# A graph kernel's TensorE queue: the order of the column blocks, the places of the late jobs, and the weights matmul put behind the once-tiles

## The chip, the cores and the metric

The kernel runs on one core of one Trainium2 chip. The metric is the time of one execution on the device, in microseconds (us). Its engines are PE (TensorE, matmuls), ACT (ScalarE), DVE (VectorE), POOL (GpSimd) and SP (SyncE, which here only issues transfers). Each works through its own list of instructions in order, and they wait for one another by semaphores.

## What is computed

Two layers over a graph of N = 4096 nodes with D = 128 features; `adj` is a 4096 x 4096 matrix, almost all zeros. Cut to what matters:

```python
h = relu(layernorm(x))
msg = h @ W0 + B0
sens = exp(-(1.0 / adj - 1.0) ** 2 / (2 * 0.5 * 0.5))
x = x + where(adj < 1.0, sens, 0.0) @ msg          # first layer
h = relu(layernorm(x))
A = adj + eye(4096)
d = sum(A, axis=1) ** (-0.5)
x = x + relu((d[:, None] * A * d[None, :]) @ (h @ W1.T))   # second layer
```

The first layer needs a function of every element of `adj`. The second needs row sums of `adj` and, for each block of rows, the product of `adj` with `support` = d * (h @ W1.T), whose rows exist only once the first layer has finished for them.

## The kernel before

**Tiling.** `adj` is cut in 8 x 8 blocks of 512 x 512. A turn g (0 to 7) is one block row, a unit u = 8g + idx (0 to 63) one block. The column block of a unit is `col(u)`, read from the table `ORDER` (L31 to L35). Units are loaded in pairs (`load`, L288) into `raw`, a ring of three.

**A unit.** DVE transposes the block into `kept`, a ring of three (`turn`, L665), and makes `wt`, a ring of five, from it (`cut`, L680). ACT runs over `wt` in four passes: Ln (`log`), Exp (`invert`), Square (`square`), Exp (`weigh`, L565). In turns 0 to 3 DVE takes the square of some units (`quad`, L686: every second unit from turn 1 on), and ACT has three passes there (`weigh`, L562). PE multiplies the result with `msg` and adds it up in `acc0` over the turn (`multiply_weights`, L394), LAG = 2 units behind. In turns 0 to 3 PE also sums the columns of `kept` (`sum_tiles`, L425); from turn 4 on DVE sums the rows (`row_sum`, L673).

**The end of a turn.** When the last weights matmul of turn g is in `acc0`, ACT copies it (`copy_x1t`, L591), PE transposes it (`turn_x1`, L448), DVE adds it to x and takes the moments (`own_rows`, `make_x1`, L748 to L780), PE transposes the result (`turn_hid`, L454), ACT copies that (`copy_hid`, L603), PE multiplies it with W1 (`multiply_support`, L460), and DVE scales it (`make_support`, L791). Then rows g of `support` are ready (semaphore `sup_done`, value g + 1). The row sums come over `turn_sums` (L432, turns 1 to 4) or `sum_quads` (L440, later). All of this is done in turn g + 1, at the steps that `STEPS` (L88) gives for turns before and from turn 5. `copy_x1t` stands on ACT at idx 1 in turns 1 to 4 and idx 2 later, ahead of the weights pass of the unit before.

**The second layer.** Block (g, c) with c < g can be multiplied while it is still in `kept`, as `support` rows c exist (`at_once`; `mix_once`, L407). I call it a once-tile. The others are spilled to DRAM by SP (`store`, L307) and come back later by POOL (L362) into `late`, three slots: a job (r, c), multiplied by `mix_late` (L417). `JOBS` (L64) says at the end of which unit PE does which job; 16 more stand in `TAIL` behind the last unit. A slot of `kept` is used again three units later, and `turn` waits until it is spilled or multiplied. From turn 6 on the once-tiles go to banks 0 and 1, which hold rows 0 and 1 before that, and ACT copies these out first (`evict`, L607; `mix_once` waits for it).

**What sets the order.** The lists on all engines are written out by the loops over u; no scheduler takes part. PE's list of one unit is in the lines L471 to L499. In turn g, before, its first two units do `multiply_weights` first, and the once-tile, if any, behind it.

Of the kernel before, what the change touches and what calls it, by code (L numbers as in the profile page):

```python
# [18 lines left out]
G = 8  # L19
# [5 lines left out]
LAG = 2  # L25
# [1 line left out]
UNITS = 2 * PAIRS  # L27

ORDER = [[0, 1, 2, 3, 4, 5, 6, 7]]  # L31
for turn_row in range(1, G):
    young = turn_row - 1
    others = [c for c in range(G) if c // 2 != young // 2]
    ORDER.append([c for c in others if c > young] + [c for c in others if c < young] + [young ^ 1, young])  # L35


def col(u):

    return ORDER[u // G][u % G]  # L40


def at_once(u):

    return col(u) < u // G
# [12 lines left out]
def once_count(u):  # L58
# [2 lines left out]

JOBS = {15: [(0, 0)], 24: [(0, 1)], 26: [(1, 1)],  # L64
# [4 lines left out]
TAIL = [(2, 6), (3, 6), (4, 6), (5, 6), (6, 6), (0, 5), (0, 6), (1, 6),  # L69
        (2, 7), (3, 7), (4, 7), (5, 7), (6, 7), (7, 7), (0, 7), (1, 7)]  # L70
IN_TURN = [job for u in sorted(JOBS) for job in JOBS[u]]
LOADED = IN_TURN + [job for job in TAIL if job != (G - 1, G - 1)]
# [19 lines left out]
def step_at(g, idx, name):  # L92

    return g >= 1 and idx == STEPS[name][g >= EARLY_TURNS]
# [10 lines left out]
def first_job(u):  # L105

    return sum(len(JOBS[v]) for v in JOBS if v < u)

# [19 lines left out]
def build(nc, x, adj, w0, b0, w1, out):  # L128
# [6 lines left out]
    with ctx:  # L135
# [230 lines left out]
        def _(pe):  # L366
            def turn_h0(c):
                pe.wait_ge(h0_done, c + 1)
                if c >= 1:
                    pe.wait_ge(h0_t_done, c)  # L370
                for a in range(8):
                    last = nc.tensor.transpose(turn_bank[a // 4][:, (a % 4) * P:(a % 4 + 1) * P],
                                               support[:, c * 8 + a, :], ident[:])
                last.then_inc(h0_turned, 1)

            def multiply_msg(c):
                pe.wait_ge(h0_t_done, c + 1)
                if c >= 1:
                    pe.wait_ge(msg_done, c)
                for a in range(8):  # L380
                    src = (hid_t, x1t)[a // 4]
                    last = nc.tensor.matmul(msg_bank[a // 4][:, (a % 4) * P:(a % 4 + 1) * P],
                                            src[:, (a % 4) * P:(a % 4 + 1) * P], w0_sb[:], start=True, stop=True)
                last.then_inc(m_multiplied, 1)

            def multiply_weights(u):
                first, last = u % G == 0, u % G == G - 1
                pe.wait_ge(wt_done, u + 1)
                if u < G and u % 2 == 0:
                    pe.wait_ge(msg_done, u // 2 + 1)  # L390
                if first and u >= G:
                    pe.wait_ge(x1t_copied, u // G)
                for k in range(T):
                    mm = nc.tensor.matmul(acc0[:], msg[:, col(u) * T + k, :], wt[:, u % WTS, k, :],  # L394
                                          start=(first and k == 0), stop=(last and k == T - 1))
                mm.then_inc(acc0_done, 1)

            def mix_once(u):
                g, c = u // G, col(u)
                pe.wait_ge(turned, u + 1)  # L400
                if c == g - 1:
                    pe.wait_ge(sup_done, g)
                first = [v for v in range(g * G, g * G + G) if at_once(v)][0] == u
                if first and g >= 6:
                    pe.wait_ge(evicted, g - 5)
                for k in range(T):
                    mm = nc.tensor.matmul(once_bank[g][:], support[:, c * T + k, :], kept[:, u % KEPT, k, :],  # L407
                                          start=(first and k == 0), stop=False)
                mm.then_inc(once_done, 1)

            def mix_late(j, bank, start, stop):
                r, c = LOADED[j]
                slot = late_slot(j)
                pe.wait_ge(late_loaded[slot], 16 * slot_count(j))
                pe.wait_ge(sup_done, c + 1)
                for k in range(T):
                    mm = nc.tensor.matmul(bank[:], support[:, c * T + k, :], late_tile(slot)[:, k, :],  # L417
                                          start=(start and k == 0), stop=(stop and k == T - 1))
                mm.then_inc(late_done, 1)

            def sum_tiles(u):
                pe.wait_ge(turned, u + 1)
                bank = sum_bank[u // G]
                for k in range(T):
                    mm = nc.tensor.matmul(bank[k * B:(k + 1) * B, :], ones[:], kept[:, u % KEPT, k, :],  # L425
                                          start=(u % G == 0), stop=(u % G == G - 1))
                mm.then_inc(tiles_summed, 1)

            def turn_sums(g):
                pe.wait_ge(sums_copied, g + 1)  # L430
                for a in range(T):
                    mm = nc.tensor.matmul(side[:, a:a + 1], hid_t[:, a * P:(a + 1) * P], thirty_second[:],  # L432
                                          start=True, stop=True)
                mm.then_inc(quads_summed, 1)

            def sum_quads(g):
                pe.wait_ge(summed, C4 * (g + 1 - PE_SUMS))
                if g == PE_SUMS:
                    pe.wait_ge(quads_done, 2)
                nc.tensor.matmul(side[:, 0:T * Q * C4], quad_sum[:].rearrange("p q i -> p (q i)"),  # L440
                                 rowpart[:, g % 2].rearrange("p a q c -> p (a q c)"),
                                 start=True, stop=True).then_inc(quads_summed, 1)

            def turn_x1(g):
                pe.wait_ge(x1t_copied, g + 1)
                pe.wait_ge(rows_owned, g + 1)
                for a in range(T):
                    last = nc.tensor.transpose(side[:, a * P:(a + 1) * P], x1t[:, a * P:(a + 1) * P], ident[:])  # L448
                last.then_inc(x1_turned, 1)

            def turn_hid(g):
                pe.wait_ge(hid_done, g + 1)
                for a in range(T):
                    last = nc.tensor.transpose(side[:, a * P:(a + 1) * P], hid[:, a, :], ident[:])  # L454
                last.then_inc(hid_turned, 1)

            def multiply_support(g):
                pe.wait_ge(hid_t_done, g + 1)
                for a in range(T):
                    mm = nc.tensor.matmul(side[:, a * P:(a + 1) * P], hid_t[:, a * P:(a + 1) * P], w1t[:],  # L460
                                          start=True, stop=True)
                mm.then_inc(sup_multiplied, 1)
# [8 lines left out]
            for u in range(UNITS):  # L471
                g, idx = u // G, u % G
                if g == 0 and idx % 2 == 0:
                    turn_h0(idx // 2)
                    multiply_msg(idx // 2)
                if g > PE_SUMS and step_at(g, idx, "sum_quads"):
                    sum_quads(g - 1)
                if step_at(g, idx, "turn_hid"):
                    turn_hid(g - 1)
                if step_at(g, idx, "multiply_support"):  # L480
                    multiply_support(g - 1)
                if g < PE_SUMS:
                    sum_tiles(u)
                if g >= 1 and idx < LAG:
                    multiply_weights(u - LAG)
                if 1 <= g <= PE_SUMS and step_at(g, idx, "sum_quads"):
                    turn_sums(g - 1)
                if at_once(u) and idx < G - 1 and not (g == 7 and idx == 0):
                    mix_once(u)
                if step_at(g, idx, "turn_x1"):  # L490
                    turn_x1(g - 1)
                if idx >= LAG:
                    multiply_weights(u - LAG)
                for i, (r, c) in enumerate(JOBS.get(u, [])):
                    mix_late(first_job(u) + i, mix[r], r == 0 and c == 0, (r, c) in ((0, 4), (1, 5)))
                if g == 7 and idx == 0:
                    mix_once(u)
                if g >= 1 and idx == G - 1:
                    mix_once(u)  # L499
# [376 lines left out]
```

## Time and profile before

| | before |
|---|---|
| median of three runs | 594.31 us (593.92 to 595.24) |
| the profiled execution, on the device | 593.92 us |
| its span in the profile | 592.1 us |
| PE / DVE / ACT / POOL busy | 528.7 / 472.2 / 462.4 / 41.4 us |
| mean granted clock of TensorE | 0.965 |

A row of the views "in time" gives the start of a group of instructions in us from the start of the span, its length, engine, line, operation, what is written from what, the number of records, and in brackets the idle time before it and who ended that. A 128x512 float32 matmul leaves two records, so "x8" are the four matmuls of one unit. Ends on PE are modelled; the distance of two starts is the better measure. Idle time of an engine that nobody waits for costs nothing.

### The profile page before, as it was taken

The page shows a single profiled execution, that of the slowest core. Times are in us where ns is not written, and L with a number is a line of the kernel's source. Part 1 is how long each engine was busy: PE and PEld are TensorE (multiplying, and loading weights), DVE is VectorE, ACT ScalarE, POOL GpSimd, SP SyncE. Part 2 cuts the span into 40 slices and gives each one's busy share as a digit, 9 for nine tenths or more (in the row PEclk, how much of TensorE's full clock was granted, in tenths as well). Part 3 has the DMA queues.
Part 4 walks back from the last instruction along what each step waited for, and adds up shares of the span by engine and source line. Part 5 has one row for each costly group of instructions (what it writes and reads, how often), then busy time and mean ns, then how long its engine had stood idle before and what let it go on. Part 6 is the DMA issues. An engine that isn't in the chain of part 4 may idle for free.

```text
span 592.1 us, 4974 instructions
## 1 busy us (share of the span) xinstructions
PE 528.7 (89%) x1579; PEld 239.3 (40%) x1579; DVE 472.2 (80%) x552; ACT 462.4 (78%) x305; POOL 41.4 (7%) x68
## 2 busy tenths in 40 slices
PE   2458796979989999999979998989999999999994
PEld 1244433323433444344434444434444444445452
DVE  5899988999899898999999599995999379003156
ACT  2299899999999999998999949999699948900010
POOL 0343300000000000000000000000000000201000
PEclk9759897999999999999979999999999999999998
DMA  6999999999999999979989959994888220399122
GB/s 170 223 234 318 331 330 336 344 326 295 367 323 339 346 344 260 303 232 355 231 192 315 254 163 251 343 261 104 213 213 214 71 71 6 137 424 361 66 71 71
DMA packets 93340, 145.19 MB, mean 245 GB/s; under 512 B 10369, under 2 KB 84354, under 8 KB 84354
## 3 DMA queue, kind: packets, MB, share of 16 engines
q1 hardware_dynamic: 88274, 108.17, 66.8%
q0 software_dynamic: 5040, 36.70, 16.6%
q8 instruction: 12, 0.20, 0.1%
q14 instruction: 14, 0.11, 0.1%
HBM read 106.04 MB, written 38.80 MB: 245 GB/s over the span
## 4 chain that ended last, share of the span: by engine, by line
PE 45%; ACT 23%; DVE 15%; SPq 8%; issue 5%; DMA 3%; DVEq 0%
PE acc L394 17%; PE mix L417 12%; PE mix L407 10%; SPq L296 7%; ACT wt L546 6%; ACT wt L551 6%; DVE kept L665 6%; ACT wt L556 5%; ACT wt L565 5%; DVE wt L680 3%; DVE rowpart L673 2%; DMA adj_t_spill<-kept 2%; PE acc L417 2%; PE mix L425 1%; DVE wt L686 1%
## 5 line engine op out<-in xcount | busy, mean ns | idle before, releaser
L394 PE MATMUL acc<-wt,msg 128*128 128x512 f32 x512 | 238.1, 609 | 15.8 <-ACT wt L565 8.9
L394 PEld LDWEIGHTS acc<-wt,msg 128*128 128x128 f32 x512 | 95.7, 193 | 146.1 <-issue 121.3
L665 DVE STREAM_TRANSPOSE kept<-raw 128x2048 f32<-128x2048 f32 x64 | 147.4, 2304 | 6.9 <-DMA adj_t_spill<-kept 5.1
L680 DVE SCALAR_TENSOR_TENSOR wt<-kept 128x2048 f32<-128x2048 f32 x64 | 146.5, 2288 | 1.7
L546 ACT ACTIVATE wt<-wt 128x2048 f32<-128x2048 f32 x64 | 121.7, 1902 | 19.9 <-DVE wt L680 19.9
L551 ACT ACTIVATE wt<-wt 128x2048 f32<-128x2048 f32 x64 | 121.6, 1900 | 0.5
L407 PE MATMUL mix<-kept,support 128*128 128x512 f32 x224 | 101.2, 595 | 1.7 <-DVE kept L665 1.7
L565 ACT ACTIVATE wt<-wt 128x2048 f32<-128x2048 f32 x50 | 95.0, 1899 | 0.0
L556 ACT ACTIVATE wt<-wt 128x2048 f32<-128x2048 f32 x50 | 94.9, 1897 | 0.0
L417 PE MATMUL mix<-late,support 128*128 128x512 f32 x208 | 93.5, 593 | 1.3 <-DVE support L791 1.3
L673 DVE TENSOR_REDUCE rowpart<-raw 128x16 f32<-128x4096 f32 x16 | 70.1, 4380 | 0.0
L407 PEld LDWEIGHTS mix<-kept,support 128*128 128x128 f32 x224 | 41.8, 190 | 54.4 <-issue 51.6
L417 PEld LDWEIGHTS mix<-late,support 128*128 128x128 f32 x208 | 39.2, 190 | 49.9 <-issue 49.9
L362 POOL DMA_DIRECT2D late<-adj_t_spill x26 | 13.9, 535 | 454.6 <-PE mix L417 375.4
L425 PE MATMUL mix<-kept,ones 128*32 128x512 f32 x256 | 35.1, 621 | 9.4 <-DVE kept L665 9.4
L762 DVE TENSOR_TENSOR x<-side,x 128x512 f32<-128x512 f32 x8 | 5.5, 686 | 43.2 <-PE side L448 43.2
L686 DVE SCALAR_TENSOR_TENSOR wt<-wt 128x2048 f32<-128x2048 f32 x14 | 32.0, 2287 | 7.0 <-ACT wt L551 6.9
L603 ACT COPY hid_t<-side 128x512 f32<-128x512 f32 x8 | 4.6, 574 | 29.5 <-PE side L454 29.5
L649 ACT COPY kept<-mix 128x512 f32<-128x512 f32 x6 | 3.5, 585 | 29.9 <-PE mix L417 26.6
L562 ACT ACTIVATE wt<-wt 128x2048 f32<-128x2048 f32 x14 | 26.5, 1895 | 0.0
L347 POOL TENSOR_SCALAR support<-x,mv 128x128 f32<-128x128 f32 x24 | 21.9, 928 | 40.1 <-DVE mv L705 40.1
L830 DVE TENSOR_TENSOR kept<-mix,support 128x512 f32<-128x512 f32 x6 | 4.1, 689 | 19.2 <-PE mix L508 19.2
(87 smaller groups left out, 254.2 us busy)
## 6 DMA issues: line engine op xcount, KB each, us to landing
raw<-in_adj_dram SPq DMA_DIRECT2D x512, 128.0 KB, 6.3
adj_t_spill<-kept SPq DMA_DIRECT2D x35, 1024.0 KB, 9.8
late<-adj_t_spill POOLq DMA_DIRECT2D x26, 1024.0 KB, 8.4
raw<-adj_t_spill POOLq DMA_DIRECT2D x9, 1024.0 KB, 9.1
x<-in_x_dram SPq DMA_DIRECT2D x32, 64.0 KB, 2.7
out_dram<-kept SPq DMA_DIRECT2D x32, 64.0 KB, 1.8
w_sb<-in_L_gnn_W_dram SPq DMA_DIRECT2D x1, 64.0 KB
late<-in_L_gnn_W_dram SPq DMA_DIRECT2D x1, 64.0 KB
```

What stands on the lines that cost most here:

```text
L296: sp.dma_start(raw[q * B:(q + 1) * B, n % RAW, e:e + 4], adj_parts[g // 2, g % 2, col(2 * n) // 2, q, :, e:e + 4]).then_inc(raw_loaded[n % ...
L394: mm = nc.tensor.matmul(acc0[:], msg[:, col(u) * T + k, :], wt[:, u % WTS, k, :], start=(first and k == 0), stop=(last and k == T - 1))
L407: mm = nc.tensor.matmul(once_bank[g][:], support[:, c * T + k, :], kept[:, u % KEPT, k, :], start=(first and k == 0), stop=False)
L417: mm = nc.tensor.matmul(bank[:], support[:, c * T + k, :], late_tile(slot)[:, k, :], start=(start and k == 0), stop=(stop and k == T - 1))
L425: mm = nc.tensor.matmul(bank[k * B:(k + 1) * B, :], ones[:], kept[:, u % KEPT, k, :], start=(u % G == 0), stop=(u % G == G - 1))
L546: nc.scalar.activation(v, v, ACT.Ln, bias=LN_GUARD).then_inc(ln_done, 1)
L551: nc.scalar.activation(v, v, ACT.Exp, scale=-1.0).then_inc(inv_done, 1)
L556: nc.scalar.activation(v, v, ACT.Square, bias=-1.0).then_inc(square_done, 1)
L565: nc.scalar.activation(v, v, ACT.Exp, scale=-2.0).then_inc(wt_done, 1)
L665: nc.vector.transpose(dst, src).then_inc(turned, 1)
L673: nc.vector.tensor_reduce(dst, src, AX_X, ALU.add).then_inc(summed, 1)
L680: nc.vector.scalar_tensor_tensor(out=wt[:, u % WTS], in0=v, scalar=CUTOFF, in1=v, op0=ALU.is_lt, op1=ALU.mult).then_inc(cut_done, 1)
```

## The change

Three tables and lines change, none of them what is computed.

1. `ORDER`: in turns 3 to 6 the columns before were those above g - 1 first, then those below. Now they are ascending, with the last two as before. So the once-tiles stand at the start of a turn (turns 3 and 4: idx 0 and 1; turns 5 and 6: idx 0 to 3) and the spilled ones behind. Turns 0, 1, 2 and 7 keep their order.
2. `JOBS`: (0,1) and (1,1) go from units 24 and 26 to 22 and 23, (0,2), (1,2), (2,2) from 32, 33, 34 to 30, 31, 33, and (0,3), (1,3), (2,3) from 40, 41, 42 to 38, 39, 41. Turn 2 has two jobs where it had none and turn 5 four where it had six; turns 3 and 4 keep two and three, at other units.
3. PE's list: in the first two units of a turn `multiply_weights` goes behind `mix_once` and `turn_sums`; in turn 6 the first once-tile goes behind the weights and the jobs of its unit, as in turn 7.

```diff
 for turn_row in range(1, G):
     young = turn_row - 1
-    others = [c for c in range(G) if c // 2 != young // 2]
-    ORDER.append([c for c in others if c > young] + [c for c in others if c < young] + [young ^ 1, young])
+    ORDER.append([c for c in range(G) if c // 2 != young // 2] + [young ^ 1, young])
...
-JOBS = {15: [(0, 0)], 24: [(0, 1)], 26: [(1, 1)],
-        32: [(0, 2)], 33: [(1, 2)], 34: [(2, 2)],
-        40: [(0, 3)], 41: [(1, 3)], 42: [(2, 3)], 43: [(3, 3)],
+JOBS = {15: [(0, 0)], 22: [(0, 1)], 23: [(1, 1)],
+        30: [(0, 2)], 31: [(1, 2)], 33: [(2, 2)],
+        38: [(0, 3)], 39: [(1, 3)], 41: [(2, 3)], 43: [(3, 3)],
         46: [(0, 4)], 47: [(1, 4)], 49: [(2, 4)], 51: [(3, 4)], 53: [(4, 4)],
...
                 if g < PE_SUMS:
                     sum_tiles(u)
-                if g >= 1 and idx < LAG:
-                    multiply_weights(u - LAG)
+                if at_once(u) and idx < G - 1 and not (g >= 6 and idx == 0):
+                    mix_once(u)
                 if 1 <= g <= PE_SUMS and step_at(g, idx, "sum_quads"):
                     turn_sums(g - 1)
-                if at_once(u) and idx < G - 1 and not (g == 7 and idx == 0):
-                    mix_once(u)
                 if step_at(g, idx, "turn_x1"):
                     turn_x1(g - 1)
-                if idx >= LAG:
+                if u >= LAG:
                     multiply_weights(u - LAG)
                 for i, (r, c) in enumerate(JOBS.get(u, [])):
                     mix_late(first_job(u) + i, mix[r], r == 0 and c == 0, (r, c) in ((0, 4), (1, 5)))
-                if g == 7 and idx == 0:
+                if g >= 6 and idx == 0:
                     mix_once(u)
```

The changed file is two lines shorter, so its L392, L405, L415, L423 and L430 are L394, L407, L417, L425 and L432 of before.

PE's list before, from the weights of unit 21 (in unit 23) to those of unit 23 (in unit 25). `acc0` takes weights, `mix0` and `mix1` the jobs of rows 0 and 1, `mix2<-kept` the once-tiles of turn 2, `mix3<-kept` those of turn 3, `ones` and `thirty_second` stand for the column sums and turn_sums:

```order
L394 MATMUL acc0<-wt,msg 128x512 x4
L407 MATMUL mix2<-kept,support 128x512 x4
L425 MATMUL mix5<-kept,ones 32x512 x4
L394 MATMUL acc0<-wt,msg 128x512 x4
L417 MATMUL mix0<-late,support 128x512 x4
L425 MATMUL mix5<-kept,ones 32x512 x4
L394 MATMUL acc0<-wt,msg 128x512 x4
L432 MATMUL side<-thirty_second,hid_t 128x1 x4
```

And now, from the same weights of unit 21 to those of unit 23:

```order
L392 MATMUL acc0<-wt,msg 128x512 x4
L415 MATMUL mix1<-late,support 128x512 x4
L405 MATMUL mix2<-kept,support 128x512 x4
L423 MATMUL mix5<-kept,ones 32x512 x4
L405 MATMUL mix3<-kept,support 128x512 x4
L392 MATMUL acc0<-wt,msg 128x512 x4
L423 MATMUL mix5<-kept,ones 32x512 x4
L405 MATMUL mix3<-kept,support 128x512 x4
L430 MATMUL side<-thirty_second,hid_t 128x1 x4
L392 MATMUL acc0<-wt,msg 128x512 x4
```

Between the two weights stood one job and one once-tile; now one job (another), three once-tiles and turn_sums. The job of row 0 has gone to unit 22, ahead of this piece.

The second place is PE's list around turn_hid(4) (L454) and multiply_support(4) (L460), units 44 to 46, before:

```order
L394 MATMUL acc0<-wt,msg 128x512 x4
L454 MATMUL side<-ident,hid 128x128 x4
L407 MATMUL mix5<-kept,support 128x512 x4
L394 MATMUL acc0<-wt,msg 128x512 x4
L460 MATMUL side<-w1t,hid_t 128x128 x4
L394 MATMUL acc0<-wt,msg 128x512 x4
L417 MATMUL mix0<-late,support 128x512 x4
```

and now:

```order
L392 MATMUL acc0<-wt,msg 128x512 x4
L452 MATMUL side<-ident,hid 128x128 x4
L392 MATMUL acc0<-wt,msg 128x512 x4
L458 MATMUL side<-w1t,hid_t 128x128 x4
L392 MATMUL acc0<-wt,msg 128x512 x4
L415 MATMUL mix0<-late,support 128x512 x4
```

Between turn_hid(4) and the weights of unit 44 stood a once-tile, which is now earlier in the turn.

## Rows read from the trace of the kernel before

**Rows 1.** The page: busy us, share of the span and records of each engine.

```profile
PE 528.7 (89%) x1579; PEld 239.3 (40%) x1579; DVE 472.2 (80%) x552; ACT 462.4 (78%) x305; POOL 41.4 (7%) x68
```

**Rows 2.** Stretches: busy us of PE, PEld, DVE, ACT, POOL (records); clock, DMA share, GB/s.

```profile
180.00:240.00 60.00, 59.88 (x200) 24.70 (x199) 53.50 (x48) 57.67 (x36) 1.05 (x2) 1.00 1.07 325
...
300.00:360.00 60.00, 57.17 (x133) 25.52 (x134) 52.43 (x38) 50.32 (x33) 2.11 (x4) 0.94 0.88 237
```

**Rows 3.** Who waited for whom, ACT, 206 to 500 us: sum, times, longest.

```profile
ACT hid_t L603 <- PE side L454: 25.5, 3, 10.9
...
ACT wt L546 <- DVE wt L680: 5.5, 6, 1.6
```

**Rows 4.** Who waited for whom, PE, 180 to 520 us.

```profile
PE acc L394 <- ACT wt L565: 4.1, 3, 3.3
...
PE acc L394 <- ACT x1t L591: 3.1, 2, 2.3
...
PE mix L407 <- DVE kept L665: 1.7, 2, 1.4
...
PE mix L417 <- DVE support L791: 1.3, 1, 1.3
```

**Rows 5.** The chain that ended last, in time: start us, us, what.

```profile
356.29 1.80 ACT wt L546
...
423.93 3.43 PE acc L394 x8
```

**Rows 6.** PE in time, start of turn 3: start, us, what.

```profile
204.71 0.95 PE L432 MATMUL side<-thirty_second,hid_t 128*128 128x1 f32 x8
...
205.59 1.07 PE L425 MATMUL mix<-kept,ones 128*32 128x512 f32 x8
```

**Rows 7.** ACT in time, turns 2 to 4: start, us, what, idle time before.

```profile
150.90 0.58 ACT L591 COPY x1t<-acc 128x512 f32<-128x512 f32 x1 [0.83 <-PE acc L394]
...
204.91 0.58 ACT L591 COPY x1t<-acc 128x512 f32<-128x512 f32 x1 [1.29 <-PE acc L394]
...
231.58 1.89 ACT L565 ACTIVATE wt<-wt 128x2048 f32<-128x2048 f32 x1
...
234.32 1.91 ACT L546 ACTIVATE wt<-wt 128x2048 f32<-128x2048 f32 x1 [0.85 <-DVE wt L680]
...
241.07 1.91 ACT L546 ACTIVATE wt<-wt 128x2048 f32<-128x2048 f32 x1 [1.10 <-DVE wt L680]
...
259.71 0.57 ACT L591 COPY x1t<-acc 128x512 f32<-128x512 f32 x1
```

**Rows 8.** PE in time, turns 4 to 7.

```profile
302.08 6.76 PE L394 MATMUL acc<-wt,msg 128*128 128x512 f32 x8 [3.29 <-ACT wt L565]
...
354.96 0.60 PE L454 MATMUL side<-ident,hid 128*128 128x128 f32 x4
...
368.52 3.67 PE L417 MATMUL mix<-late,support 128*128 128x512 f32 x8 [1.28 <-DVE support L791]
...
398.78 3.67 PE L394 MATMUL acc<-wt,msg 128*128 128x512 f32 x8 [2.33 <-ACT x1t L591]
...
476.38 0.60 PE L448 MATMUL side<-ident,x1t 128*128 128x128 f32 x4
```

**Rows 9.** ACT in time: copy_hid in turns 5 and 6.

```profile
355.59 0.59 ACT L603 COPY hid_t<-side 128x512 f32<-128x512 f32 x1 [9.02 <-PE side L454]
...
420.53 0.59 ACT L603 COPY hid_t<-side 128x512 f32<-128x512 f32 x1 [5.58 <-PE side L454]
```

**Rows 10.** DVE in time: first row of make_x1(4), last of make_support(4).

```profile
341.42 0.69 DVE L762 TENSOR_TENSOR x<-side,x 128x512 f32<-128x512 f32 x1 [7.30 <-PE side L448]
...
367.25 1.13 DVE L791 TENSOR_SCALAR support<-side,scale 128x128 f32<-128x128 f32 x4
```

**Rows 11.** The page, DMA issues: KB each, us from issue to landing.

```profile
adj_t_spill<-kept SPq DMA_DIRECT2D x35, 1024.0 KB, 9.8
...
late<-adj_t_spill POOLq DMA_DIRECT2D x26, 1024.0 KB, 8.4
```

## The prediction, on record before the changed kernel ran

> **What bounds the kernel now.** I read the busy shares, then the stretches, then who waited for whom, then the rows of PE, ACT and DVE in order of time. Time on the device is 593.92 us for the profiled execution, of which 592.1 us are the span. PE is busy for 528.7 us, ACT for 462.4, DVE for 472.2 [rows 1]. So no engine but PE could set the end alone, and PE has 63 us without a matmul. From 180 to 240 us PE has no gap, from 300 to 360 it has 2.8 us of gaps and a lower clock (0.94) [rows 2]. The link between PE and ACT is what matters: ACT waits for PE three times in front of copy_hid, for 25.5 us in sum [rows 3], and PE waits for ACT, DVE or a copy for 4.1 + 3.1 + 1.7 + 1.3 = 10.2 us between 180 and 520 us [rows 4]. The reader is to see that each of these engines works through a fixed order: when ACT stands in front of a copy of PE's result, the weights of the next units, which need nothing of that copy, stand behind it.
>
> **Prices.** Eight matmul records with a moving tile of 512 columns (one unit of L394, L407 or L417) take 3.43 us back to back; one pass of ACT takes 1.80 [rows 5]. In turns 4 to 7 ACT makes four passes a unit, 7.2 us; in turns 1 to 3 every second unit has three, so 6.3 us a unit. PE has 4.4 us a unit to do in turn 3 without a job or a once-tile (weights 3.43, column sums 1.0), less than ACT's 6.3, and more than ACT with two of them. I write W(u) for the weights of unit u on PE, wt(u) for ACT's last pass over them, J(r,c) for a job, once(u) for mix_once.
>
> **Part 1, jobs (0,1) and (1,1) in turn 2, and onces at the start of turn 3.** The counts on PE are unchanged; 3.43 us each, only their places move. PE runs without a gap here, so what goes ahead of W(23) delays it. Ahead of its end now come J(1,1), once(24), once(25) and the four small matmul pairs of turn_sums (0.88 us from 204.71 to the next sum) [rows 6]: 3 x 3.43 + 0.88 = 11.2 us. J(0,1) was ahead of it before too. W(23) ended at 204.7 (where L432 begins). In turn 2 the same swap of turn_sums and W(15) adds 0.9, because ACT already waited for W(15) there (0.83) [rows 7]. So W(23) ends at 216.8. ACT's copy_x1t(2), which came 1.3 us too early at 204.91 [rows 7], now waits some 13 us, and all of ACT behind it is 11.9 us late. DVE's own_rows(2) and make_x1(2) wait likewise. This is the first and largest term.
>
> **Part 2, the rest of turn 3.** PE has in hand J(1,1) and two onces, 10.3 us of work done early, but it can't use that: its next units wait for wt(24), wt(25) and so on from the late ACT. wt(28) was ready at 231.58 + 1.8 = 233.4, ACT without a pause since the copy [rows 7]; now 245.3. PE, with fewer matmuls than ACT has passes, stands for about 7 us in gaps of 0.7 to 2.6. Behind W(28) PE then has nine full items in a row (W28, J02, W29, J12, once31, once32, W30, once33, W31) and 2.2 us of small ones, so W(31) ends at 245.3 + 30.9 + 2.2 = 278.4. ACT comes to copy_x1t(3) at 216.8 + 54.8 - 1.95 = 269.7 (the distance of the two copies before, less the two waits of 0.85 and 1.10 that vanish) [rows 7], and waits another 8.7 us. It was there without a wait at 259.71 before.
>
> **Part 3, turns 4 and 5.** From that copy ACT paces PE: wt(32) at 280.7, wt(37) 5 x 7.2 + 0.7 later, 317.4. PE's wait of 3.29 us before W(37) at 302.08 goes, as does its slow stretch (6.76 us instead of 3.43) [rows 8], since J(0,3) now lies ahead of it; both are in the absolute times that follow. From W(37) PE has eleven full items to turn_x1(4): 317.4 + 37.7 + 0.2 = 355.3, then W(41), J(3,3), W(42): turn_hid(4) at 366.2, against 354.96 [rows 8]. That is 11.2 us late with one once-tile (3.43) more done. ACT, at copy_hid(4) by 361.3, waits 5 us there, where it waited 9.02 [rows 9]: here 4 us come back, not more. Two terms are new behind it. W(44) needs wt(44), 7.2 us after that copy, while PE has only W(43) and 0.9 us ahead of it: a gap of 3.4 us, where 0.2 was. And J(0,4) at unit 46 needs support rows 4, which DVE ends 26.9 us after it starts make_x1(4) (341.42 to 368.38) [rows 10]; it starts after turn_x1(4), at 355.8, and ends at 382.7. PE comes there at 378, so J(0,4) starts at 382.7 instead of 368.52, 14.2 us late.
>
> **Part 4, turn 6 to the end.** PE is back to back: from the end of J(0,4) at 386.1 eleven items to turn_x1(5) at 424.1, three more to turn_hid(5) at 434.9; ACT waits 8 us there instead of 5.58 [rows 9]. In turn 6 PE catches ACT again at once(56), the first write to a bank which ACT must have copied out (evict): ACT is there at 465.4 (29.3 us after log(53)), PE ends W(54) at 464.2, gap 1.2. Then six items and 0.2: turn_x1(6) at 486.0 + 3.6 = 489.6 to 490. It was at 476.38 [rows 8]. From here to the end the two orders are the same but for one exchange without a wait, so the delay stays: **+13.6 us**. 593.92 + 13.6 = 607.5. The median of the three runs is 594.31, 0.4 above the profiled one.
>
> **Costed at nothing.** The first once-tile of turn 6 moves behind the weights and needs evict(0); ACT passes that at 395, PE comes at 398.5. If that cover is gone, 4 us. Spills of turns 3 to 6 go two units later; a spill lands in 9.8 us and a kept slot is used three units on, 18 us or more. Jobs want their tile earlier; a late tile lands in 8.4 us, and three jobs ahead frees its slot, over 17 us [rows 11]. Without that cover one job stands for up to 8.4 us. None of the SP and POOL queues has a new wait, only other counts.
>
> **The clock.** Gaps of 3.29 us before W(37) were followed by matmuls at half rate for 3.3 us more (granted 1.2 instead of 2.4 GHz), a gap of 2.33 us at 398.78 by none [rows 8]. The two gaps in front of W(44) and J(0,4) are such long ones, but the slow W(44) then eats up the wait for J(0,4), so I take 0; the other end is 3.3 us for each of two to three gaps.
>
> **Rivals.**
> (a) *Refill, faster.* Two jobs leave turn 5, where PE has 19 full items against 57.6 us of ACT, for turns 2 to 4. If ACT's later slack (25.5 + 5.5 us of waits [rows 3]) takes up the 11.9 and 8.7 us, then PE decides, and loses its 10.2 us of waits and the 3.3 us of slow clock: between 580.4 and 593.9, at best guess 594 - 6.9 (two jobs) = 587. It decides from the point where ACT's waits sum to less than the 32.3 us (25.5 + 5.5 + 1.3) of before; I count 13 + 8.7 + 5 + 1.3 + 8 + 10.9 = 47. For it speaks only that PE's work is conserved. The Trainium skill, Perfetto Trace Analysis, section Optimization Strategies, asks that the matmul engine be kept as highly used as possible; by that rule the early jobs are a gain and the time would be this rival's. The rows of ACT's waits speak against it.
> (b) *Turn 5 is kinder.* If the gap at W(44) and the wait of J(0,4) do not come (DVE or ACT less late than I count), 3.4 + 4.7 - 1.5 = 6.6 us go: 601.
> (c) *The clock takes its share* at two long gaps: 607.5 + 3.3 to 6.6 = 611 to 614.
> (d) *Nothing*: the moves cancel, 594.
>
> **How the numbers follow.** Forecast 607.5 (604 to 611) 0.60; (b) 0.14; (c) 0.16; (a) 0.06; (d) 0.02; something else that is slower still 0.02. The range for 8 in 10 takes in (b) and most of (c): 600 to 613.5. A difference under 0.2% (1.2 us) can't be told from none. Faster 0.06, same 0.02, slower 0.92.
>
> **What would show it.** In the changed trace: ACT's wait for PE before copy_x1t near 204 us should be about 13 us and the next one about 9; PE gaps of one to three us between 216 and 246; the wait before copy_hid in turn 4's place 5 us; W(44) and J(0,4) preceded by gaps of 3 to 5 us; turn_x1(6) near 490. Wrong I am if the copy near 204 waits under 6 us, or if PE has no gap in turn 3.

## The result: 3.1% slower, and the profile after

The changed kernel takes 613.25 us (612.34 to 613.88, 4 runs), the one before 594.77 us (593.92 to 596.02, 4 runs). The ratio is 1.0308, with a 95% interval of 1.0283 to 1.0333. The profiled execution took 612.8 us, its span is 611.0 us. Of the page, the busy shares and the transpose of DVE (idle time before it and who ended that, last):

```profile
PE 536.8 (88%) x1579; PEld 240.1 (39%) x1579; DVE 472.7 (77%) x552; ACT 462.2 (76%) x305; POOL 41.4 (7%) x68
...
L661 DVE STREAM_TRANSPOSE kept<-raw 128x2048 f32<-128x2048 f32 x64 | 147.5, 2305 | 6.0 <-DMA adj_t_spill<-kept 4.4
```

ACT and DVE are as busy as before [rows 1], and PE is 8 us busier with the same number of records. No work was added, so the time went into waits and into slower matmuls. Who waited for whom on ACT from 140 to 520 us, then on PE from 140 to 530 us (us in total, times, longest):

```profile
ACT x1t L587 <- PE acc L392: 28.9, 4, 13.4
...
ACT hid_t L599 <- PE side L452: 23.1, 3, 9.9
...
ACT wt L542 <- DVE wt L676: 0.8, 2, 0.4
```
```profile
PE acc L392 <- ACT wt L561: 21.4, 11, 4.2
...
PE mix L415 <- DVE support L787: 2.5, 1, 2.5
```

ACT now waits 28.9 us for the last weights of a turn, in front of copy_x1t; from 206 us on it had no such wait before, and its waits for copy_hid and for DVE were those of [rows 3]. PE waits 21.4 us for ACT's weights; 17.9 us of them lie between 180 and 520 us, where it was 4.1 [rows 4]. The two answer each other: where ACT stands in front of a copy of PE's result, PE later stands in front of ACT's passes.

ACT in order of time (start, us, what, idle time before): the two copies of turns 3 and 4, and copy_hid(4). They answer to [rows 7] and [rows 9]. From ACT's lines on the changed file is four lines shorter, so its L542, L561, L587, L599 and L603 are L546, L565, L591, L603 and L607 of before.

```profile
217.37 0.59 ACT L587 COPY x1t<-acc 128x512 f32<-128x512 f32 x1 [13.36 <-PE acc L392]
...
280.85 0.59 ACT L587 COPY x1t<-acc 128x512 f32<-128x512 f32 x1 [10.76 <-PE acc L392]
...
369.44 0.59 ACT L599 COPY hid_t<-side 128x512 f32<-128x512 f32 x1 [5.74 <-PE side L452]
```

PE in order of time: W(26) and W(28) behind the first copy, W(33) and W(35) behind the second, W(37), then turn_x1(4), turn_hid(4), W(44), J(0,4), W(53), the first once-tile of turn 7, turn_x1(6). They answer to [rows 8].

```profile
232.56 3.70 PE L392 MATMUL acc<-wt,msg 128*128 128x512 f32 x8 [2.07 <-ACT wt L561]
...
245.97 5.28 PE L392 MATMUL acc<-wt,msg 128*128 128x512 f32 x8 [2.50 <-ACT wt L561]
...
290.49 5.21 PE L392 MATMUL acc<-wt,msg 128*128 128x512 f32 x8 [2.38 <-ACT wt L561]
...
305.57 3.70 PE L392 MATMUL acc<-wt,msg 128*128 128x512 f32 x8 [3.29 <-ACT wt L561]
...
319.97 3.70 PE L392 MATMUL acc<-wt,msg 128*128 128x512 f32 x8
...
358.06 0.60 PE L446 MATMUL side<-ident,x1t 128*128 128x128 f32 x4
...
368.80 0.60 PE L452 MATMUL side<-ident,hid 128*128 128x128 f32 x4
...
377.88 5.40 PE L392 MATMUL acc<-wt,msg 128*128 128x512 f32 x8 [4.15 <-ACT wt L561]
...
385.81 5.32 PE L415 MATMUL mix<-late,support 128*128 128x512 f32 x8 [2.53 <-DVE support L787]
...
455.98 3.70 PE L392 MATMUL acc<-wt,msg 128*128 128x512 f32 x8 [1.05 <-ACT wt L561]
...
470.94 3.67 PE L405 MATMUL mix<-kept,support 128*128 128x512 f32 x8 [0.96 <-ACT mixed L603]
...
495.27 0.60 PE L446 MATMUL side<-ident,x1t 128*128 128x128 f32 x4
```

From turn_x1(6) to the end of the span it is 611.0 - 495.3 = 115.7 us, and 592.1 - 476.4 = 115.7 before [rows 8]. So the 18.9 us of the difference are made before that, and all but 1.3 us of them after 204 us. Those 1.3 us are there when PE comes to W(20), at 181.79 us instead of 180.48: 0.3 us since copy_x1t(1) came at 151.22 instead of 150.90, and 1.0 us since W(18), behind the same gap, ran slowly in this execution and not in the one before. W(18) after, then before:

```profile
166.41 5.40 PE L392 MATMUL acc<-wt,msg 128*128 128x512 f32 x8 [2.07 <-ACT wt L561]
```
```profile
166.09 3.70 PE L394 MATMUL acc<-wt,msg 128*128 128x512 f32 x8 [2.07 <-ACT wt L565]
```

Busy time by stretches (us, then PE, PEld, DVE, ACT, POOL, the clock, the DMA share and GB/s), from 204 us to turn_x1(6), after and then before:

```profile
204.00:496.00 292.00, 269.00 (x710) 119.46 (x709) 242.11 (x191) 250.42 (x156) 7.39 (x14) 0.98 0.81 221
```
```profile
204.00:477.00 273.00, 263.31 (x702) 118.06 (x701) 241.27 (x190) 251.82 (x156) 7.92 (x15) 0.99 0.87 238
```

PE stands for 292.0 - 269.0 = 23.0 us in the one and for 273.0 - 263.3 = 9.7 us in the other. 13.3 of the 19 us are gaps on PE; the other 5.7 are one more group of column sums (eight records, 1.1 us, since PE entered the stretch 1.3 us further behind) and slower matmuls: the stretch has 564 records of L392, L405 and L415 (of L394, L407 and L417 before) in both, and they are busy for 261.9 us now and 258.2 before.

### The profile page after: what moved, and what is told of

The parts are those of the page before. It is cut to its first block, busy times and chain, and to the rows that moved or that the text cites. A ratio compares the mean times of both kernels' runs of the same rounds, so it can differ in the third digit from the quotient of the medians.

```text
span 611.0 us, 4974 instructions
## 1 busy us (share of the span) xinstructions
PE 536.8 (88%) x1579; PEld 240.1 (39%) x1579; DVE 472.7 (77%) x552; ACT 462.2 (76%) x305; POOL 41.4 (7%) x68
## 4 chain that ended last, share of the span: by engine, by line
PE 51%; ACT 32%; DVE 11%; issue 3%; SPq 2%; DMA 1%; DVEq 0%
PE acc L392 18%; PE mix L405 14%; PE mix L415 13%; ACT wt L542 8%; ACT wt L547 8%; ACT wt L561 7%; ACT wt L552 6%; DVE kept L661 3%; DVE wt L676 3%; ACT wt L558 2%; PE acc L415 2%; PE mix L423 1%; PE side L415 1%; SPq L294 1%; DVE bn L697 1%
## 5 line engine op out<-in xcount | busy, mean ns | idle before, releaser
L392 PE MATMUL acc<-wt,msg 128*128 128x512 f32 x512 | 243.8, 621 | 30.8 <-ACT wt L561 26.8
L392 PEld LDWEIGHTS acc<-wt,msg 128*128 128x128 f32 x512 | 97.2, 197 | 162.8 <-issue 115.9
L542 ACT ACTIVATE wt<-wt 128x2048 f32<-128x2048 f32 x64 | 121.7, 1902 | 13.6 <-DVE wt L676 13.6
L405 PE MATMUL mix<-kept,support 128*128 128x512 f32 x224 | 100.9, 595 | 1.0 <-ACT mixed L603 1.0
L415 PE MATMUL mix<-late,support 128*128 128x512 f32 x208 | 95.1, 601 | 2.5 <-DVE support L787 2.5
L561 ACT ACTIVATE wt<-wt 128x2048 f32<-128x2048 f32 x50 | 95.0, 1901 | 0.0
L405 PEld LDWEIGHTS mix<-kept,support 128*128 128x128 f32 x224 | 41.8, 190 | 53.5 <-issue 53.5
L415 PEld LDWEIGHTS mix<-late,support 128*128 128x128 f32 x208 | 39.9, 193 | 52.6 <-issue 52.6
L423 PE MATMUL mix<-kept,ones 128*32 128x512 f32 x256 | 36.5, 644 | 6.8 <-DVE kept L661 6.7
L682 DVE SCALAR_TENSOR_TENSOR wt<-wt 128x2048 f32<-128x2048 f32 x14 | 32.0, 2289 | 12.0 <-ACT wt L547 11.9
L587 ACT COPY x1t<-acc 128x512 f32<-128x512 f32 x8 | 4.7, 582 | 39.8 <-PE acc L392 39.8
L599 ACT COPY hid_t<-side 128x512 f32<-128x512 f32 x8 | 4.6, 574 | 27.1 <-PE side L452 27.1
```

The source lines that it names most:

```text
L542: nc.scalar.activation(v, v, ACT.Ln, bias=LN_GUARD).then_inc(ln_done, 1)
L561: nc.scalar.activation(v, v, ACT.Exp, scale=-2.0).then_inc(wt_done, 1)
```

## The experiments

The theory has two engines that wait for each other through a chain that stands at fixed places of their lists: the last weights of a turn, ACT's copy, turn_x1, make_x1, turn_hid, copy_hid. Each run takes one part of the change alone, undoes one, or moves this chain. All of them compute the full result. Kernels that were timed together share their runs of the kernel before: 595.5 us for weights_first, jobs_only, order_only and copy_later, 595.6 us for order_34, order_56, early_turns and early_turns_jobs, 594.9 us for changed_early and job_behind. Ratios are to these.

### Each part by itself

**weights_first**: the new ORDER and JOBS, PE's list within a unit as before.

```diff
                 if g < PE_SUMS:
                     sum_tiles(u)
-                if at_once(u) and idx < G - 1 and not (g >= 6 and idx == 0):
-                    mix_once(u)
+                if g >= 1 and idx < LAG:
+                    multiply_weights(u - LAG)
                 if 1 <= g <= PE_SUMS and step_at(g, idx, "sum_quads"):
                     turn_sums(g - 1)
+                if at_once(u) and idx < G - 1 and not (g == 7 and idx == 0):
+                    mix_once(u)
                 if step_at(g, idx, "turn_x1"):
                     turn_x1(g - 1)
-                if u >= LAG:
+                if idx >= LAG:
                     multiply_weights(u - LAG)
...
-                if g >= 6 and idx == 0:
+                if g == 7 and idx == 0:
                     mix_once(u)
```

> The new ORDER and the new JOBS, PE's list within a unit as before: in the first two units of a turn the weights come ahead of the once-tile and turn_sums. Theory (the wait chain): what PE does ahead of W(23) and W(31) delays ACT's copy of acc0, all ACT passes stand behind that copy, and ACT then paces PE. In the changed kernel the two copies waited 13.4 and 10.8 us. Here one once-tile (3.43 us) and turn_sums (0.9) fall behind W(23), so that copy should wait about 8 us; W(31) should end about 10 us earlier than in the changed kernel (281), near 271. I expect 603 us (600 to 606), about 10 under the changed kernel. Rival A (the early jobs alone cost it): the time stays within 3 us of the changed kernel's 613. Rival B (the slow clock behind long gaps is what costs): 613 less one or two times 1.7 us, 610 to 612.

Measured: 605.95 us (604.83 to 608.31), ratio 1.0168 (1.0134 to 1.0201). ACT in order of time, the two copies of turns 3 and 4:

```profile
213.40 0.59 ACT L590 COPY x1t<-acc 128x512 f32<-128x512 f32 x1 [9.03 <-PE acc L393]
...
272.68 0.59 ACT L590 COPY x1t<-acc 128x512 f32<-128x512 f32 x1 [6.53 <-PE acc L393]
```

The copies wait 9.0 and 6.5 us instead of 13.4 and 10.8, and the time falls by 7.3 us against the changed kernel. Rivals A and B are out. It falls by less than the 10 I had expected: the second copy came at 272.7, near the 271 foreseen, but turn 5 keeps its gaps (4.16 us before W(44), 2.76 before J(0,4)).

**jobs_only**: the kernel before with the new JOBS.

```diff
-JOBS = {15: [(0, 0)], 24: [(0, 1)], 26: [(1, 1)],
-        32: [(0, 2)], 33: [(1, 2)], 34: [(2, 2)],
-        40: [(0, 3)], 41: [(1, 3)], 42: [(2, 3)], 43: [(3, 3)],
+JOBS = {15: [(0, 0)], 22: [(0, 1)], 23: [(1, 1)],
+        30: [(0, 2)], 31: [(1, 2)], 33: [(2, 2)],
+        38: [(0, 3)], 39: [(1, 3)], 41: [(2, 3)], 43: [(3, 3)],
```

> The kernel before with the new JOBS alone. Theory (the wait chain): W(23) ends only one job (3.43 us) later, 208.2 instead of 204.7, so ACT waits about 5 us at its copy instead of 1.3; later ACT waits for DVE (5.5 us in sum before) take that up. The job ahead of W(37) fills the 3.29 us gap there and keeps the clock up (3.3 us more), and turn 5 has two jobs fewer ahead of turn_hid(4), so ACT's wait there shrinks from 9.0 to about 2 us. turn_x1(4) comes near 334 instead of 340.8, and the end with it: 587.5 us (584 to 591), faster than before. Rival A (the early jobs alone cost it, since PE has no gap in turn 2's end): slower than before by 3 to 7 us, 598 to 602.

Measured: 596.23 us (593.37 to 598.84), ratio 1.0002 (0.9977 to 1.0026): no difference. Both sides missed. ACT's copies of turns 3 and 4, then PE at W(39) and at W(40), the weights that wait for copy_x1t(4):

```profile
208.83 0.59 ACT L591 COPY x1t<-acc 128x512 f32<-128x512 f32 x1 [4.65 <-PE acc L394]
...
264.43 0.59 ACT L591 COPY x1t<-acc 128x512 f32<-128x512 f32 x1 [2.85 <-PE acc L394]
```
```profile
320.23 3.70 PE L394 MATMUL acc<-wt,msg 128*128 128x512 f32 x8 [1.00 <-ACT wt L565]
...
333.40 3.67 PE L394 MATMUL acc<-wt,msg 128*128 128x512 f32 x8 [2.60 <-ACT x1t L591]
```

The first copy waits 4.65 us, as the wait chain says, and the gap of 3.29 us before W(37) [rows 8] is down to none there; PE's next gap over 0.3 us, before W(39) at 320.2, is 1.0 us. But what PE wins by that it loses at W(40): ACT, 3 us late from its two copies, makes copy_x1t(4) only at 333, and PE waits for it 2.6 us. turn_x1(4) starts at 340.3 instead of 340.8, not near 334. I had counted PE's list alone from W(37) on and left out that ACT's next copy stands in it. In this trace the early jobs cost about as much at the copies as they fill later.

**order_only**: the kernel before with the new ORDER.

```diff
-    others = [c for c in range(G) if c // 2 != young // 2]
-    ORDER.append([c for c in others if c > young] + [c for c in others if c < young] + [young ^ 1, young])
+    ORDER.append([c for c in range(G) if c // 2 != young // 2] + [young ^ 1, young])
```

> The kernel before with the new ORDER alone; jobs and PE's list within a unit as before. Theory (the wait chain): once(24) comes ahead of W(23), 3.43 us, once(32) ahead of W(31) likewise, so the two copies come 3.4 and 4 us later; the gap before W(37) stays, and two more once-tiles lie ahead of turn_hid(4) in turn 5 (units 40 and 41), which puts J(0,4) some 6 us later, less what a once-tile done early gives back. 597 us (594.5 to 601). Rival A: the order alone is harmless, 594.8 within 1 us. A rival C (transfers: spills late in the turn hold slots of kept): DVE shows new waits for spills of over 2 us.

Measured: 606.65 us (605.18 to 608.97), ratio 1.0178 (1.0144 to 1.0212). The order alone costs 11.1 us, not 2. ACT's copies of turns 3 and 4, then PE at W(44) and J(0,4):

```profile
210.46 0.59 ACT L590 COPY x1t<-acc 128x512 f32<-128x512 f32 x1 [4.71 <-PE acc L393]
...
269.02 0.59 ACT L590 COPY x1t<-acc 128x512 f32<-128x512 f32 x1 [3.11 <-PE acc L393]
```
```profile
373.35 6.55 PE L393 MATMUL acc<-wt,msg 128*128 128x512 f32 x8 [4.15 <-ACT wt L564]
...
381.27 3.67 PE L416 MATMUL mix<-late,support 128*128 128x512 f32 x8 [1.37 <-DVE support L790]
```

The copies wait 4.7 and 3.1 us, as expected. What I had not counted for this run is the gap of 4.15 us before W(44) in turn 5, which comes with the order alone; J(0,4) starts 12.8 us later than before, where I had some 6. DVE waits for a spill three times in this trace, all before 146 us, 6.3 us in sum (5.1 in the kernel before, 4.4 in the changed one, whose line of the page stands above). In turns 3 to 7 it never does, so rival C is out.

**order_34** and **order_56**: the new ORDER in turns 3 and 4, or in 5 and 6, alone.

```diff
     others = [c for c in range(G) if c // 2 != young // 2]
-    ORDER.append([c for c in others if c > young] + [c for c in others if c < young] + [young ^ 1, young])
+    older = [c for c in others if c > young] + [c for c in others if c < young]
+    ORDER.append((others if turn_row in (3, 4) else older) + [young ^ 1, young])
```

order_56 has (5, 6) in the last line.

> The kernel before with the new ORDER in turns 3 and 4 alone. The new ORDER in all four turns cost 11 us, and I had forecast 2. Theory (two places): in turns 3 and 4 the once-tiles ahead of W(23) and W(31) hold back the copies of acc0; in turns 5 and 6 the once-tiles that stood behind turn_hid are missing there, so that PE finds nothing to do while ACT and DVE make wt(44) and support rows 4. The first place alone should put turn_x1(4) some 4 us later than before (345 instead of 341) and leave turns 5 and 6 as they were: 599 us (596.5 to 601.5). Rival E (all of it is at the start, in turns 3 and 4): 606.

> The kernel before with the new ORDER in turns 5 and 6 alone. Theory (two places): gaps of about 4 us before W(44) and 1 to 3 us before J(0,4) appear as in the changed kernel, turn_hid(4) to turn_hid(5) takes about 71 us instead of 64.9, and the time is 603 us (600 to 606). Rival E: within 1.5 us of before, 595.

Measured: order_34 602.35 us (601.22 to 604.01), ratio 1.0128 (1.0095 to 1.0161); order_56 600.42 us (599.18 to 601.51), ratio 1.0093 (1.0062 to 1.0124). That is +6.8 and +4.8, in sum 11.6 where order_only had 11.1; by the ratios it is 2.2% against 1.8%, which their intervals allow. So the two places add up within the noise, and rival E is out at both. The sizes were off: I expected 4 and 8. PE in order_34 (W(28), W(35), W(37), turn_x1(4)), then in order_56 (W(44), J(0,4)):

```profile
239.81 5.40 PE L395 MATMUL acc<-wt,msg 128*128 128x512 f32 x8 [2.39 <-ACT wt L566]
...
293.92 3.70 PE L395 MATMUL acc<-wt,msg 128*128 128x512 f32 x8 [3.65 <-ACT wt L566]
...
308.32 5.40 PE L395 MATMUL acc<-wt,msg 128*128 128x512 f32 x8 [3.50 <-ACT wt L566]
...
346.38 0.60 PE L449 MATMUL side<-ident,x1t 128*128 128x128 f32 x4
```
```profile
368.23 6.58 PE L395 MATMUL acc<-wt,msg 128*128 128x512 f32 x8 [4.15 <-ACT wt L566]
...
376.16 3.67 PE L418 MATMUL mix<-late,support 128*128 128x512 f32 x8 [1.35 <-DVE support L792]
```

In turns 3 and 4 PE's waits for ACT have more weight than I gave them, turn_x1(4) comes at 346.4 (5.6 us late). In turn 5 the two gaps are as forecast, but turn_hid(4) to turn_hid(5) takes 69.2 us instead of 71 (64.9 before); the wait of 2.33 us before W(48) [rows 8] is not in this trace.

### Moving the chain

**copy_later**: the changed kernel; ACT's copy one unit later in turns 3 and 4.

```diff
-                if step_at(g, idx, "copy_x1t"):
+                if g >= 1 and idx == (2 if g >= 3 else 1):
                     copy_x1t(g - 1)
```

> The changed kernel, but ACT makes copy_x1t one unit later in turns 3 and 4 (idx 2 in place of 1), so that three more passes of ACT lie ahead of it. PE's list is untouched. Theory (ACT stands in front of its copy with the passes behind it): the wait of 13.4 us falls to about 8, the one of 10.8 to about 2, ACT is 5 us and then 14 us earlier than in the changed kernel, turn_x1(4) comes near 344 instead of 358, and the time is 599 us (596 to 603). Rival D (PE itself is late by its own work and not by ACT): the time stays within 2 us of 613, since PE's work and its order are the same.

Measured: 604.17 us (601.68 to 607.48), ratio 1.0119 (1.0082 to 1.0155): 9 us under the changed kernel, with PE's list as in it. ACT in order of time, both copies and its next wait:

```profile
219.72 0.59 ACT L587 COPY x1t<-acc 128x512 f32<-128x512 f32 x1 [7.81 <-PE acc L392]
...
278.29 0.59 ACT L587 COPY x1t<-acc 128x512 f32<-128x512 f32 x1 [2.58 <-PE acc L392]
...
283.79 1.91 ACT L542 ACTIVATE wt<-wt 128x2048 f32<-128x2048 f32 x1 [3.10 <-DVE wt L676]
```

The waits are 7.8 and 2.6 us, as expected (8 and 2). So it is ACT's place in front of the copy, with passes behind it that need nothing of it, that turned PE's delay into lost time, for some 9 of the 18.5 us; rival D is out. Of the 14 us that I expected 9 came, and turn_x1(4) at 352.7 instead of 344. One reason stands in the trace: ACT ran into DVE (3.1 us for cut at 283.8), which the copy's wait had hidden. How much of the missing 5 us that is, no run shows; the profiled execution is the slowest of the four.

**early_turns**: the kernel before, with turn_x1 and turn_hid one unit earlier from turn 5 on.

```diff
-STEPS = {"own_rows": (2, 3), "copy_x1t": (1, 2), "turn_x1": (2, 3), "make_x1": (3, 4), "copy_hid": (3, 4),
-         "turn_hid": (4, 5), "multiply_support": (5, 6), "make_support": (5, 7), "sum_quads": (1, 1)}
+STEPS = {"own_rows": (2, 3), "copy_x1t": (1, 2), "turn_x1": (2, 2), "make_x1": (3, 4), "copy_hid": (3, 4),
+         "turn_hid": (4, 4), "multiply_support": (5, 6), "make_support": (5, 7), "sum_quads": (1, 1)}
```

> The kernel before, with turn_x1 at idx 2 and turn_hid at idx 4 from turn 5 on (they stood at 3 and 5): nothing is added, the chain acc0, copy, turn_x1, make_x1, turn_hid, copy_hid is only asked for sooner. Theory (what this chain waits for in PE's list is what holds back ACT, and ACT PE): turn_x1(4) near 331 instead of 340.8, turn_hid(4) near 348 instead of 355, ACT's wait before copy_hid 2 us instead of 9, the gaps before J(0,4) (1.28) and W(48) (2.33) gone: 590.5 us (587.5 to 593), faster than before. Rival F (PE is bound by its own work there): 594.8 within 1.5 us. A third outcome: PE waits at the new place of turn_x1 for DVE's own_rows, and it is slower.

Measured: 589.89 us (587.86 to 591.56), ratio 0.9903 (0.9872 to 0.9935): faster than the kernel before, by 5.7 us where 4.3 were expected. PE at turn_x1(4) and turn_hid(4), then ACT at copy_hid(4):

```profile
333.47 0.66 PE L448 MATMUL side<-ident,x1t 128*128 128x128 f32 x4 [2.02 <-ACT x1t L591]
...
351.13 0.60 PE L454 MATMUL side<-ident,hid 128*128 128x128 f32 x4
```
```profile
351.77 0.59 ACT L603 COPY hid_t<-side 128x512 f32<-128x512 f32 x1 [2.04 <-PE side L454]
```

ACT waits 2.0 us there instead of 9.0 [rows 9]. The gaps of 1.28 and 2.33 us before J(0,4) and W(48) [rows 8] are not in this trace; one of 2.0 us came at the new place of turn_x1(4), where PE waits for ACT's copy. Nothing was added or taken away, and rival F is out. **early_turns_jobs**, the same with the JOBS of the change:

> The same with the new JOBS as well. The new JOBS alone made no difference (1.000), since the gap before W(37) went and others of 0.8 to 2.6 us came. Theory: the gains of the early turns are kept, the rest stays even: 590 us (587 to 593). If ACT's late copy_x1t(4) (333.4) then sets the pace, it is no better than early_turns.

Measured: 590.52 us (589.03 to 592.82), ratio 0.9923 (0.9895 to 0.9951). As with jobs_only, the jobs neither help nor hurt.

**changed_early**: the same two numbers of STEPS in the changed kernel.

> The changed kernel, with turn_x1 at idx 2 and turn_hid at idx 4 from turn 5 on. In the changed kernel the gaps before W(44) (4.15 us) and J(0,4) (2.53) and the slow matmuls behind them all hang on turn_x1(4), at 358.1: DVE's make_x1(4) starts with it, and cut(45), wt(44) and support rows 4 stand behind make_x1(4). Theory (position of this chain in PE's list): turn_x1(4) near 351, the gap before W(44) gone, the one before J(0,4) under 2 us, 603 us (600 to 606), 10 under the changed kernel; more than the 5.7 us that the same two numbers gave before, since the new ORDER has longer gaps to give back. Rival G (the gaps come from ACT's lateness since W(23) and W(31), not from the chain's place): under 5 us gained, 608 to 613.

Measured: 603.0 us (598.08 to 604.57), ratio 1.0116 (1.0064 to 1.0168), 10 us under the changed kernel. PE at turn_x1(4), W(44) and J(0,4):

```profile
354.81 0.60 PE L446 MATMUL side<-ident,x1t 128*128 128x128 f32 x4
...
377.56 3.70 PE L392 MATMUL acc<-wt,msg 128*128 128x512 f32 x8 [0.22 <-ACT wt L561]
...
382.55 3.67 PE L415 MATMUL mix<-late,support 128*128 128x512 f32 x8 [1.29 <-DVE support L787]
```

The gap of 4.15 us before W(44) is 0.22, the one of 2.53 before J(0,4) is 1.29, and both matmul groups run at full clock (3.7 us, not 5.4). The gaps of 1.05 and 0.96 us before W(53) and once(56) are not in this trace either. turn_x1(4) comes 3.3 us sooner, not the 7 that I expected, and rival G (under 5 us gained) is out. **job_behind**: the changed kernel, one job moved from ahead of turn_hid(4) to behind it.

```diff
-        38: [(0, 3)], 39: [(1, 3)], 41: [(2, 3)], 43: [(3, 3)],
+        38: [(0, 3)], 39: [(1, 3)], 41: [(2, 3)], 45: [(3, 3)],
```

> The changed kernel with job (3,3) at the end of unit 45 instead of 43, so that one full item lies between turn_hid(4) and W(44) and not ahead of turn_hid(4). Theory (the gaps hang on turn_x1(4), which stays where it is, as job (3,3) is behind it in both): turn_hid(4) comes 3.4 us sooner, the gap before W(44) shrinks by the 3.4 us of the job, but wt(44) and support rows 4 are ready at the same time, so J(0,4) starts within 1 us of 385.8, and the time stays at 613 within 1.5 us. Rival H (a missing filler behind turn_hid is by itself the loss of turn 5): 3.4 us or more gained, 608 to 610.

Measured: 612.47 us (612.42 to 613.27), ratio 1.0306 (1.0280 to 1.0332). Same as the changed kernel. PE at turn_x1(4), turn_hid(4), W(44), J(0,4); this execution is some 2 us late already at turn_x1(4):

```profile
360.21 0.60 PE L446 MATMUL side<-ident,x1t 128*128 128x128 f32 x4
...
367.51 0.60 PE L452 MATMUL side<-ident,hid 128*128 128x128 f32 x4
...
380.02 5.21 PE L392 MATMUL acc<-wt,msg 128*128 128x512 f32 x8 [4.15 <-ACT wt L561]
...
387.95 3.67 PE L415 MATMUL mix<-late,support 128*128 128x512 f32 x8 [2.71 <-DVE support L787]
```

turn_hid(4) comes 7.3 us behind turn_x1(4) instead of 10.7, and J(0,4) 27.7 us behind it, as in the changed kernel (385.81 - 358.06 = 27.75). Against my words the gap before W(44) did not shrink either. It is 4.15 us although one more job lies between turn_hid(4) and it: PE has reached that point at the same time in both, since the job only changed sides, and wt(44) hangs on cut(45), which stands on DVE behind make_x1(4): ACT has copy_hid(4) sooner here, but its first pass behind that waits 3.81 us for cut(45), where it was 0.38 in the changed kernel. The total forecast held, the gap's did not. Rival H is out: a filler behind turn_hid is worth nothing while turn_x1(4) stays.

## Why the prediction was right, and where its sizes were off

The sign and the mechanism held. 613.25 us lies in the range of 600 to 613.5, but by 0.25 us, less than the spread of the runs, and two of the four runs lie above it: that it fell inside is luck. The forecast of 607.5 was 5.7 us low. Step by step, forecast against the trace after:

| step | forecast | trace |
|---|---|---|
| copy_x1t(2): late by, wait | 11.9, 13 us | 12.5, 13.4 us |
| gaps on PE in turn 3, in sum | 7 us | 0.90 + 0.85 + 2.07 + 0.63 + 2.50 = 6.95 us |
| copy_x1t(3): time, wait | 278.4, 8.7 us | 280.85, 10.8 us |
| wt(37) lets W(37) start | 317.4 | 319.97 |
| turn_x1(4) | 355.3 | 358.06 |
| copy_hid(4), wait | 5 us | 5.7 us |
| gap before W(44) | 3.4 us | 4.15 us |
| J(0,4) starts | 382.7 | 385.81 |
| turn_x1(5) | 424.1 | 428.96 |
| gap at once(56) | 1.2 us | 0.96 us |
| turn_x1(6) | 489.6 to 490 | 495.27 |

**Part 1 (the copy of turn 3)** held to 0.6 us in sum, though not in its parts. From W(20) to the end of W(23) PE takes 35.5 us where it took 24.2: the 11.2 us of the items moved are exact. The 0.9 us for the swap in turn 2 came to 0.3 at copy_x1t(1), and the slow W(18), behind a gap that both kernels have, was not in the forecast and added 1.0. weights_first shows its cause, the items ahead of W(23); copy_later shows that the wait costs because of what stands behind the copy.

**Part 2 (PE starves in turn 3)** held, all five gaps are there. It was 1.9 us short at the second copy, for the most part because W(28) behind the gap of 2.50 us took 5.28 us instead of 3.7. job_behind shows that: its lists are the same up to there, W(28) takes 3.70 us behind the same gap, and turn_x1(3) follows turn_x1(2) after 64.25 us instead of 65.83.

**The clock** is the step that failed. I set it to 0 and took a gap of 2.33 us as the long end of the harmless ones. After gaps of 2.50, 2.38, 4.15 and 2.53 us the groups of W(28), W(33), W(44) and J(0,4) took 5.28, 5.21, 5.40 and 5.32 us. Those of W(33) and W(44) were covered by the next wait, as I had said of W(44); those of W(28) and J(0,4) were not, 1.6 us each. That is 3.2 of the 5.5 us that turn_x1(6) comes later than forecast, and the slow W(18) of turn 2 added another 1.0, which is in the 0.6 us of the first copy below. It is rival (c), in two places and half the size I gave it for each.

**The rest of the miss**, 2.3 us, is small items: 0.6 us at the first copy (the 1.0 of W(18) less what the swap fell short), the DVE chain behind turn_x1(4) (0.4 us of wait for cut(45)), and a gap of 1.05 us before W(53) that I had not listed.

**Which part costs what** the prediction did not say apart, and its reader could take the jobs for a cause, since J(1,1) is 3.4 of the 11.2 us of Part 1. The runs say: the new order 11.1 us (6.8 in turns 3 and 4, 4.8 in turns 5 and 6), the new place of the weights 613.25 - 605.95 = 7.3 us, the jobs nothing (1.0002 alone; 606.65 against 605.95 us with the new order). Together 18.4 of 18.5. By the ratios the order is 10.6 us and the place of the weights 8.3. These are steps of one path (the order, then the jobs, then the weights): the new place of the weights was not run without the new order.

**Rival (a), refill**, fell. The rule of the Trainium skill that it went with (Perfetto Trace Analysis, section Optimization Strategies: keep the matmul engine used as highly as possible) asks for a busy matmul engine. The matmuls put early here were of the kind that nobody waits for, ahead of the kind that ACT waits for, and PE's share of the span fell from 89% [rows 1] to 88%: this case's trace does not bear the rule out. jobs_only shows the two sides of it cancel. **Rival (b)** did not come: both gaps of turn 5 are in the trace.

**Costed at nothing** held for spills, late tiles and evict(0): no job in the trace after waits for its tile, and DVE's waits for spills are 4.4 us, no more than the 5.1 of before.

## What to carry to other kernels

When two engines work through fixed lists and pass results both ways, look for the instruction on which one waits for the other with unrelated work behind it, and count what the other has ahead of the result it waits for: each item there delays that result by its own time, however useful it is, and here moving the waiting copy (copy_later) or the items (weights_first) gave time back. Filling an engine early was worth nothing here where the fill stood ahead of such a result (jobs_only). And the version that beats both kernels, early_turns at 0.990 of the time before, came from the same reading of before's own waits: it asks for the chain's next step about when its input is there.

## What was not expected of the hardware

The same gap is not always followed by the same clock. At one place of turn 1, whose work neither of the two kernels below changes, PE waits 2.15 us for ACT. The group of eight records behind it in two executions, the kernel before and order_56 (start, us, what, idle time before):

```profile
125.50 3.70 PE L394 MATMUL acc<-wt,msg 128*128 128x512 f32 x8 [2.15 <-ACT wt L565]
```
```profile
125.51 6.76 PE L395 MATMUL acc<-wt,msg 128*128 128x512 f32 x8 [2.15 <-ACT wt L566]
```

3.70 us in one, 6.76 in the other; in the other runs with this gap 3.70 once and otherwise 5.09 to 6.76. From 125.5 to 128.9 us the granted clock is 1.00 (2.4 GHz) in the kernel before and 0.50 (1.2 GHz) in order_56. The next copy, copy_x1t(1), then waits 0.83 us in the kernel before [rows 7] and 2.96 in order_56. So a gap of a bit over 2 us may or may not put the clock down to 1.2 GHz for the next few matmuls, and one of 3.29 us before W(37) was followed by 6.76 us in the kernel before [rows 8] and by 5.40 in order_56, while in the changed kernel one of 3.29 us before W(35) was followed by 3.70 (the row of 305.57 above). That leaves a part of each price to the execution, 1.5 to 3 us a gap here. Two such places are about the spread of the runs of one kernel (592.5 to 598.5 us for the kernel before over all its runs), though no run shows that the spread comes from them.
